# Low parts of expert weights on GpSimd instead of VectorE

## The diff under test

The subtraction that makes a low weight tile moves from VectorE's program to GpSimd's, with the same operands, the same wait and the same semaphore. For period 0 it stands in GpSimd's list behind the clearing of the accumulators and of `q_value` and ahead of the building of the masks. For later periods it stands behind the low part of the hidden values, in step i of GpSimd's list where VectorE had it in step i + 3; ScalarE makes the high weight tile behind the high part of the hidden values of that same step.

```diff
             nc.gpsimd.memset(acc[:], 0.0).then_inc(acc_done, 2)
             nc.gpsimd.memset(q_value[:], NF4[0]).then_inc(q_pool, 1)
+
+            def w_low(p, slot, k, n):
+
+                pool.wait_ge(w_hi, n + 1)
+                c = k // 2
+                hi, lo, raw = ((wgu_hi, wgu_lo, raw_gu), (wd_hi, wd_lo, raw_d))[k % 2]
+                nc.gpsimd.tensor_tensor(lo[:, slot, c].rearrange("p k r -> p (k r)"), raw[:, slot, c],
+                                        hi[:, slot, c].rearrange("p k r -> p (k r)").bitcast(FP32), ALU.subtract).then_inc(w_lo, 1)
+
+            for k in range(6):
+                w_low(0, 0, k, k)
             nc.gpsimd.memset(mask_qk[:], 0.0).then_inc(a1_consts, 1)
...
                     nc.gpsimd.tensor_tensor(hid_lo[:, rs % 3, :], hid[:, rs % 2, :], hid_hi[:, rs % 3, :].bitcast(FP32),
                                             ALU.subtract).then_inc(hid_lo_done, 1)
+                    if i + 3 in PREP_STEPS and rp + 1 < PERIODS:
+                        k = PREP_STEPS.index(i + 3)
+                        w_low(p + 1, (rp + 1) % 2, k, p * 6 + (6 + k))
...
-            def w_low(p, slot, k, n):
-
-                dve.wait_ge(w_hi, n + 1)
-                c = k // 2
-                hi, lo, raw = ((wgu_hi, wgu_lo, raw_gu), (wd_hi, wd_lo, raw_d))[k % 2]
-                nc.vector.tensor_tensor(lo[:, slot, c].rearrange("p k r -> p (k r)"), raw[:, slot, c],
-                                        hi[:, slot, c].rearrange("p k r -> p (k r)").bitcast(FP32), ALU.subtract).then_inc(w_lo, 1)
...
                     nc.vector.tensor_tensor(XT_lo[:, k, at], bank(k), XT_hi[:, k, at].bitcast(FP32),
                                             ALU.subtract).then_inc(xt_lo, 1)
-                for k in EARLY_WEIGHTS[tt]:
-                    w_low(0, 0, k, k)
...
                         nf4_step(weight, (rp - 1) * STEPS + i - 1, True)
-                    if i in PREP_STEPS and rp + 1 < PERIODS:
-                        k = PREP_STEPS.index(i)
-                        w_low(p + 1, (rp + 1) % 2, k, p * 6 + (6 + k))
```

## The program it belongs to

```python
x = x + tanh(g_ffn[0]) * experts(layernorm(x))

def experts(x):                       # 2048 tokens x 256
    probs = softmax(x @ gate_weight.T)            # 32 experts
    combine = top-8 shares, cut off at a cumulated 0.8, renormalized
    for w_gu, w_d, ce in zip(gate_up_proj, down_proj, combine.T):
        g, u = split(x @ w_gu.T, 2)               # 96 each
        out = out + (silu(g) * u) @ w_d.T * ce
    return out
```

## The kernel as it stood

| | |
|---|---|
| median of 3 runs | 994.05 us (991.1 to 995.81) |
| profiled execution, its time and its span | 997.18 us, 995.4 us |
| busy over the span: TensorE, VectorE, ScalarE, GpSimd | 883.9, 752.9, 428.4, 414.5 us |
| 400 to 500 us: TensorE, VectorE, ScalarE, GpSimd busy | 96.63, 87.29, 31.58, 35.20 us |
| 500 to 600 us, the same | 96.58, 87.86, 32.12, 34.91 us |
| 600 to 700 us, the same | 96.61, 88.56, 32.19, 35.82 us |
| granted TensorE clock, 400 to 700 us | 1.00 |

### Profiler output for the unedited kernel

The page is one execution under the profiler, slowest core; times in us unless marked ns, Lnnn a source line. Parts: engine busy times, 40 slices in busy tenths (PEclk is TensorE's granted clock), DMA queues, the critical chain, the costliest instruction groups (busy, mean ns, idle before and its releaser), DMA issues.

```text
span 995.4 us, 17977 instructions
## 1 busy us (share of the span) xinstructions
PE 883.9 (89%) x5893; PEld 644.7 (65%) x5893; DVE 752.9 (76%) x1280; ACT 428.4 (43%) x703; POOL 414.5 (42%) x542
## 2 busy tenths in 40 slices
PE   4699999999877689989999999999998677788998
PEld 3355555556545568868787878777885455556775
DVE  6778787878775846999689978998677566676554
ACT  5166666666547223333333333323442333446553
POOL 7745554555124123323333343333495545645000
PEclk9599999999987979999999999999999888999999
DMA  6332323232202063313232222223535455530011
GB/s 187 103 94 67 97 66 95 66 96 73 65 3 95 1 191 100 111 54 111 71 104 61 102 74 100 63 63 107 162 107 130 96 124 130 114 82 2 3 41 43
DMA packets 57144, 86.02 MB, mean 86 GB/s; under 512 B 10091, under 2 KB 39019, under 8 KB 54011
## 3 DMA queue, kind: packets, MB, share of 16 engines
q1 hardware_dynamic: 53194, 82.75, 29.4%
q10 hardware_dynamic: 3888, 2.49, 0.9%
HBM read 68.60 MB, written 16.02 MB: 85 GB/s over the span
## 4 chain that ended last, share of the span: by engine, by line
PE 66%; DVE 12%; DMA 9%; POOL 5%; issue 5%; ACT 1%; SPq 1%; DVEq 0%; ACTq 0%; POOLq 0%
PE psum L1882 12%; PE psum L1884 11%; PE psum L1883 11%; PE psum L1821 6%; PE psum L1807 5%; PE psum L2173 4%; DMA Qst<-max_rows 4%; PE psum L1779 3%; DVE row_max L1268 3%; DMA Qg<-rows_m 3%; PE psum L2016 2%; PE psum L2145 2%; PE psum L2019 2%; PE psum L1794 2%; DMA g_scratch<-parts_g 1%
## 5 line engine op out<-in xcount | busy, mean ns | idle before, releaser
L803 POOL TENSOR_TENSOR hid_lo<-hid,hid_hi 128x512 fp32r<-128x512 f32 x96 | 140.4, 1463 | 266.0 <-ACT hid_hi L1062 265.8
L1268 DVE TENSOR_REDUCE row_max<-psum 128x2 f32<-128x512 f32 x256 | 159.8, 683 | 26.6 <-PE psum L1779 26.3
L1882 PE MATMUL psum<-XT_hi,wgu_hi 128*128 128x512 f32 x384 | 151.7, 395 | 4.5 <-DVE wd_lo L1373 3.5
L1102 ACT ACTIVATE silu_g<-psum 128x512 f32<-128x512 f32 x96 | 57.4, 598 | 226.6 <-PE psum L1884 217.0
L1884 PE MATMUL psum<-XT_hi,wgu_lo 128*128 128x512 f32 x384 | 150.1, 391 | 0.0
L1883 PE MATMUL psum<-XT_lo,wgu_hi 128*128 128x512 f32 x384 | 150.0, 391 | 0.0
L994 ACT ACTIVATE probs<-psum 128x1024 f32<-128x1024 f32 x128 | 124.3, 1022 | 56.4 <-PE psum L1807 56.3
L1411 DVE TENSOR_TENSOR gated<-psum,silu_g 128x512 f32<-128x512 f32 x96 | 65.8, 685 | 63.6 <-PE psum L1884 55.2
L1779 PE MATMUL psum<-Kst,Qst 96*128 96x256 bf16 x512 | 93.9, 288 | 13.3 <-DMA Kst<-st_scratch 7.3
L1807 PE MATMUL psum<-Qst,Kst 128*128 128x256 bf16 x512 | 80.1, 281 | 15.1 <-DMA Qst<-max_rows 14.3
L1882 PE MATMUL psum<-hid_hi,wd_hi 128*128 128x512 f32 x192 | 77.6, 404 | 10.6 <-DVE acc L1477 6.9
(11 more groups left out here) (286 smaller groups left out, 1699.7 us busy)
## 6 DMA issues: line engine op xcount, KB each, us to landing
share<-comb_scratch SPq DMA_DIRECT2D x64, 192.0 KB, 3.0
share<-comb_scratch SPq DMA_DIRECT2D x64, 128.0 KB, 3.0
st_scratch<-parts SPq DMA_DIRECT2D x16, 384.0 KB, 2.7
raw_gu<-_L_ffn_gate_up_proj_dram SPq DMA_DIRECT2D x8, 768.0 KB, 5.2
share<-comb_scratch SPq DMA_DIRECT2D x64, 64.0 KB, 2.6
Qst<-st_scratch SPq DMA_DIRECT2D x16, 192.0 KB
Kst<-st_scratch SPq DMA_DIRECT2D x16, 192.0 KB
raw_d<-in_L_ffn_down_proj_dram SPq DMA_DIRECT2D x8, 384.0 KB, 6.3
```

The lines of the kernel that those rows point to most:

```text
L803: nc.gpsimd.tensor_tensor(hid_lo[:, rs % 3, :], hid[:, rs % 2, :], hid_hi[:, rs % 3, :].bitcast(FP32), ALU.subtract).then_inc(hid_lo_done, 1)
L1268: nc.vector.tensor_reduce(row_max[:, h, :], front_bank(n + h).rearrange("p (t m) -> p t m", t=2), AX.X, ALU.max).then_inc(front_used, 1)
L1882: mm(out_ap, w_hi_ap, m_hi, start=first, stop=False)
```

## A guess before measuring

The prediction took TensorE, nearly without a break in the expert stage and idle only for a late VectorE, as the bound; -3.5 - 3.5 - 1 + 2 = -6 us gave 988 us, between 982 and 995 us.

## Measured

The kernel now needs 1.0% less time.

| | before | after |
|---|---|---|
| median | 994.05 us, 5 runs, 991.1 to 998.98 | 984.26 us, 5 runs, 983.29 to 985.25 |
| ratio after / before | | 0.9898 (95% interval 0.9866 to 0.9931) |
| span of the profiled execution | 995.4 us | 983.4 us |
| busy over the span: VectorE, GpSimd | 752.9, 414.5 us | 730.9, 472.1 us |
| 400 to 500 us: TensorE, VectorE, GpSimd busy | 96.63, 87.29, 35.20 us | 98.55, 84.01, 50.85 us |

The kernel became 1.0% faster, 9.8 us by the medians. The two profiled executions differ by more, 12.0 us; single executions of the kernel before lie up to 8 us apart.

A forecast was written before the change was run, and what follows sets the result against it.

The forecast's parts named there:

- TensorE's idle time has two causes, both VectorE: Mid expert stage, TensorE waits 6.9 us for accumulators to be drained and 3.5 us for a weight tile's low part.
- The wait for the weight tile goes, -3.5 us: Expert stage: TensorE's wait for the low part of a weight tile should go, -3.5 us.
- Half of the waits for the accumulators, -3.5 us: Expert stage: about half of TensorE's 6.9 us of waits for VectorE to drain accumulators should go, -3.5 us.
- Contention gives back 2 us of TensorE's time: Periods: 42 more GpSimd operations slow VectorE's products (1.45 us instead of 0.68 us when they meet), +2 us for TensorE.
- GpSimd takes 1.29 and 0.65 us for a subtraction, 5.8 us a period: Moved wide and narrow subtractions on GpSimd: 1.29 and 0.65 us, 5.8 us a period, which it has to spare.
- The logits, -1 us: Expert stage's entry: router's logits are copied out behind early weights; their two waits, 2.4 us, lose about 1 us.
- The way to the other side: Each of 42 operations delays VectorE 0.77 us, 32 us back for 23 saved: 1003 us; chance of slower 0.11.

## Afterwards

### Why the prediction was right, and where its terms were off

**The main cause.** VectorE, 87% busy in the expert periods and busy without a break from 408 to 447 us, is late at points at which TensorE needs it; the change takes 41.4 us of low weight tiles from it there and contention with GpSimd gives about 18 us back. Four stalls of TensorE in a turn of two periods become two, and the turn falls from 102.55 to 100.0 us, 7.6 us over three turns. With the low tiles of the periods alone moved, the kernel took 986.64 us against 996.18 us in the same comparison (ratio 0.9918, 0.989 to 0.9946); with those of the entry alone 994.24 us (0.9985, 0.9967 to 1.0003). That it is the load and not the place in the list is shown by the kernel that made the tiles on VectorE up to two steps earlier: the wait for a weight tile went, that for the accumulators grew from 6.9 to 10.9 us, and the time was 997.14 us, ratio 1.0028 (1.0009 to 1.0047).

**988 us, 982 to 995 us.** Measured 984.26 us. The direction and the range held; the forecast gain of 6 us was too small by 3.8 us. The sum put -3.5 us for the wait for a weight tile, -3.5 us for the accumulators, -1 us for the logits and +2 us for contention. By the profiles, with what it costs TensorE to start again, these are about -4.3, -3.0, -1.9 and nothing, -9.2 us together, as follows.

**TensorE's idle time has two causes, both VectorE: held.** Once GpSimd too was relieved (16 columns of each low tile from period 2 on, in place of all), TensorE waited for nothing from 400 to 700 us.

**The wait for the weight tile goes, -3.5 us: held, but a stall costs more than its idle time.** The idle time is counted from the modelled end of a matmul of 0.39 us, while matmuls in a row start 0.23 us apart; and the matmul behind a stall takes 0.50 us, so that the next one starts 0.34 us later. A stall costs its idle time plus (0.39 - 0.23) + (0.34 - 0.23) = 0.27 us. Before, 0.95 + 0.74 + 1.17 + 0.51 + 4 x 0.27 = 4.45 us a turn; after, 0.58 + 0.86 + 2 x 0.27 = 1.98 us. The difference, 2.47 us, is the 2.5 us by which the turn is shorter. The prediction summed idle times alone; the three waits for the weight tile were worth 3.5 + 3 x 0.27 = 4.3 us.

**Half of the waits for the accumulators, -3.5 us: too much.** They fell by 2.2 us, from 6.9 to 4.7 us, and from ten to seven, which makes 3.0 us with the restarts. Of the two in each turn that stayed, one shrank from 0.95 to 0.58 us and one grew from 0.74 to 0.86 us. Both are held up by the moved operations themselves: a product on VectorE stands 1.78 us beside GpSimd's wide subtraction in place of 0.68 us, right ahead of a drain.

**Contention gives back 2 us of TensorE's time: the term that failed.** It was counted as something that the move adds. But VectorE's low tiles had met GpSimd's work before: by their medians of 0.68 and 0.415 us the 42 tiles of the periods are 23.0 us, and by their means of 1.10 and 0.88 us they took 41.4 us. So 18.4 us above the medians left VectorE with them, and 18.3 us came back in its other operations: the move shifted contention and hardly added any. There was no new stall to add to the old ones; contention shows in the accumulator waits that were left, which the halving had counted already. What is left of it is worth 2 us a turn: with 16 columns in place of whole tiles the turn fell from 100.0 to 97.95 us and the kernel took 978.57 us (0.9833, 0.9812 to 0.9853).

**GpSimd takes 1.29 and 0.65 us for a subtraction, 5.8 us a period: too little, without harm.** By the medians it took 1.74 and 1.18 us, 8.8 us in a period of 50 us. It had the time: it was 51% busy from 400 to 700 us, and TensorE waited for none of its tiles from 400 to 700 us.

**The logits, -1 us: rather small.** The two waits fell from 2.4 to 0.5 us; with the entry's tiles alone moved the gain was 1.5 us by the ratio, with an interval that includes nothing.

**The way to the other side: each of 42 operations holds VectorE up by 0.77 us, 32 us back for 23 us spared.** What came back in the products with the shares, the thresholds and the last NF4 products was 9.9 + 6.7 + 1.7 = 18.3 us, 0.44 us an operation, and 41.4 us were spared, so it was far from happening.

The Trainium skill's page "SBUF — State Buffer", section "Who interferes with whom", says that a VectorE instruction with two SBUF inputs contends with a GpSimd instruction that reads SBUF, and its section "SBUF: two separate sides" that whichever starts first keeps the shared ports for its whole length while the other is blocked. The trace agrees: the product that started 0.51 us after GpSimd's subtraction ended 0.54 us after it, 1.78 us in place of 0.68 us, while the gating, which reads one operand from PSUM, kept its 0.69 us. The Trainium skill's page "Perfetto Trace Analysis", section "Optimizing Scalar/DVE Operations", warns that moving work between these two engines might not help; here it did by 1.0%.

### To carry to other kernels

What an engine is spared is its operations' mean time in the stretch, and what comes back in the operations beside them is set against that: an operation that already waits for the other engine takes its wait with it when it moves. Here the two waits, 18.4 and 18.3 us, all but cancelled. Count the cost in stalls of the engine that bounds, with their restart, and not in busy time: here 23 us less on VectorE in the periods were worth about 8 us. And an early place in the list does not help an engine that is in arrears; the wait only moves on to the next thing it owes.

### What the runs showed of the hardware

The granted clock fell at different places behind the entry. Four-microsecond windows, before and then after (the column behind GpSimd's is the granted clock):

```profile
360.00:364.00 4.00, 4.00 (x11) 3.17 (x10) 2.39 (x3) 0.49 (x1) 1.28 (x1) 0.50 0.86 225
```

```profile
360.00:364.00 4.00, 4.00 (x19) 3.28 (x18) 1.65 (x3) 1.41 (x3) 3.02 (x3) 1.00 0.90 229
```

Before, TensorE had sat idle for 3.63 us ahead of its first down product and then ran at 0.50 (1.2 GHz) until about 365 us; after, it ran at 0.50 from 348 to 356 us, in products behind which it still had to wait 1.47 us for the first down product. From the first down product to that of the next step it took 366.33 - 359.43 = 6.90 us before and 362.55 - 358.34 = 4.21 us after. With the periods alone moved the clock stood at 0.50 from 360 to 364 us, with the entry alone at 1.00, so the profile follows the entry; but the entry alone moved the time by no more than 0.33%, and the kernel with the tiles made earlier on VectorE, its entry as before, showed 0.91 there. In that last kernel a wait of 2.15 us for the accumulators, in the same place in each of three turns, was followed by a fall to 0.50 in the second and the third turn and not in the first. Whether the change sets the place of the fall in most executions, or each execution does, stays open, as each kernel here has one profile.
